# Cross-attention and routed FFN on eight cores: row maxima of the first token tile subtracted by matmuls on turned scores, those of the second by GpSimd

## The edit

Units 0 to 7 are no longer shifted before they are turned. VectorE writes the maxima of a quad of units (8 maxima for each token) into a 128x128 buffer as a rounded part and a rest (`split_max`), TensorE turns that buffer (`turn_max`), ScalarE copies it out (`keep_max`), and eight matmuls over 32 rows each, with weights of -1 in the rows of one head, add the negated maxima onto the four banks of turned scores (`less_max`), which are left open for it by `turn`. Only then do the exponentials of the quad run. Units 8 to 15 are shifted by GpSimd alone, both heads in one operation. VectorE and ScalarE shift nothing. The turned scores get four banks instead of two, and the two banks of the projections are now shared with the scores. From unit 4 on the scores are issued in pairs, and the lists of all engines are put in a new order; `low_weights(2)` stands ahead of `shift(8)` on GpSimd. An exponential always covers both heads of a unit.

```diff
-HEADS_ON = {"P": {"P": (0, 1)}, "A": {"A": (0, 1)}, "D": {"D": (0, 1)}, "S": {"A": (0,), "P": (1,)}, "T": {"D": (0,), "P": (1,)},
-            "U": {"A": (0,), "D": (1,)}}
-SHIFT_ON = "SPPAPDPDTTPPUPDP"
-EARLY = 2
+BY_MATMUL = 2
...
-        sco = sb("sco", [P, UNITS, 2, S])
+        masked = sb("masked", [P, UNITS, 2, S])
         mx = sb("mx", [P, UNITS, 2])
-        prob = sb("prob", [P, UNITS, 2, TT, P])
+        prob = sb("prob", [P, UNITS, TT, 2, P])
+        max_parts, max_rows = sb("max_parts", [P, BY_MATMUL, P], f32r), sb("max_rows", [P, BY_MATMUL, P], f32r)
+        row_of, less_row = sb("row_of", [P, 2]), sb("less_row", [P, 2, P], f32r)
...
-        ps_s, ps_t = [pb(f"ps_s{n}") for n in range(2)], [pb(f"ps_t{n}") for n in range(2)]
-        ps_o, ps_w = pb("ps_o"), pb("ps_w")
-        ps_chain = [pb(f"ps_chain{t}") for t in range(TT)]
-        score_banks = [*ps_s, ps_w]
-        ps_xn, ps_q = [ps_o[:, 0:P], ps_s[1][:, 0:P]], [ps_s[0][:, 0:P], ps_s[1][:, 0:P]]
-        ps_k, ps_v = ps_w[:, 0:S], ps_o[:, 0:TT * D]
-        ps_keys = ps_t
-        ps_queries = [ps_chain[0][:, 0:2 * P], ps_chain[1][:, 0:2 * P], ps_chain[1][:]]
-        gate_up_banks = [ps_s[1], ps_s[0], *ps_t]
-        turn_banks = [ps_w, ps_o]
+        score_banks = [pb(f"ps_s{n}") for n in range(3)]
+        ps_e = [pb(f"ps_e{r}") for r in range(PER_QUAD)]
+        ps_o = pb("ps_o")
+        ps_chain = score_banks[1:3]
+        ps_xn, ps_q = [ps_o[:, 0:P], score_banks[1][:, 0:P]], [score_banks[0][:, 0:P], score_banks[1][:, 0:P]]
+        ps_k, ps_v = ps_e[2][:, 0:S], ps_o[:, 0:TT * D]
+        ps_keys = ps_e[0:2]
+        ps_queries = [ps_e[3][:, 0:2 * P], ps_e[2][:, 0:2 * P], ps_e[3][:]]
+        gate_up_banks = [score_banks[0], *ps_e[0:3]]
+        turn_banks = [ps_e[3], ps_o]
...
-            def shift(u):
-                heads = shifted_heads("P", u)
-                at = slice(heads[0], heads[-1] + 1)
-                pool.wait_ge(maxed, maxed_before(u, heads[-1]))
-                nc.gpsimd.tensor_tensor(sco[:, u, at], sco[:, u, at], mx[:, u, at].unsqueeze(2).to_broadcast([P, len(heads), S]),
-                                        ALU.subtract).then_inc(shifted["P"], 1)
...
+            nc.gpsimd.memset(max_parts[:].bitcast(f32), 0.0).then_inc(parts_zeroed, 1)
...
+            def shift(u):
+                pool.wait_ge(maxed, maxed_before(u))
+                nc.gpsimd.tensor_tensor(masked[:, u], masked[:, u], mx[:, u].unsqueeze(2).to_broadcast([P, 2, S]), ALU.subtract)\
+                    .then_inc(shifted, 1)
...
-            shift(0)
-            shift(1)
-            shift(2)
-            shift(4)
             low_weights(0)
-            shift(6)
+            low_weights(1)
+            low_weights(2)
             shift(8)
             shift(9)
-            low_weights(1)
+            low_weights(3)
             shift(10)
             shift(11)
+            low_weights(4)
+            shift(12)
             shift(13)
-            low_weights(2)
+            shift(14)
             shift(15)
             rsqrt2(0)
-            low_weights(3)
-            low_weights(4)
             rsqrt2(1)
...
-            def scores(u):
-                groups, r = heads_of(u)
-                t, rows = tile_of(u), slice(r * ROWS, (r + 1) * ROWS)
-                if u >= 3:
-                    pe.wait_ge(maxed, maxed_before(u - 3))
-                for n, g in enumerate(groups):
+            def scores(*units):
+                for u in units:
+                    if u >= 3:
+                        pe.wait_ge(maxed, maxed_before(u - 3))
+                    if u < PAIRS and u % PER_QUAD == 0:
+                        pe.wait_ge(keys_ready[u // PER_QUAD], 1)
+                        pe.wait_ge(queries_ready[u // PER_QUAD], 1)
                     if u == PAIRS:
                         pe.wait_ge(queries_ready[2], 1)
-                    if u < PAIRS and r == 0:
-                        pe.wait_ge(keys_ready[g // 2], 1)
-                        pe.wait_ge(queries_ready[g // 2], 1)
-                    last = nc.tensor.matmul(score_banks[u % 3][:, n * S:(n + 1) * S], q_pack[rows, g, t * P:(t + 1) * P],
-                                            k_pack[rows, g, :], start=True, stop=True)
-                last.then_inc(scores_done, 1)
+                for n in range(2):
+                    for u in units:
+                        groups, r = heads_of(u)
+                        t, rows = tile_of(u), slice(r * ROWS, (r + 1) * ROWS)
+                        last = nc.tensor.matmul(score_banks[u % 3][:, n * S:(n + 1) * S], q_pack[rows, groups[n], t * P:(t + 1) * P],
+                                                k_pack[rows, groups[n], :], start=True, stop=True)
+                        if n == 1:
+                            last.then_inc(scores_done, 1)
...
             def turn(u):
-                for engine in HEADS_ON[SHIFT_ON[u]]:
-                    pe.wait_ge(shifted[engine], shifted_before(engine, u))
-                if u < 2:
-                    pe.wait_ge(keys_ready[u], 1)
+                kept = u // PER_QUAD < BY_MATMUL
+                if kept:
+                    pe.wait_ge(maxed, maxed_before(u))
                 else:
-                    pe.wait_ge(exps_done, u - 1)
+                    pe.wait_ge(shifted, u - PER_QUAD * BY_MATMUL + 1)
+                if u == 0:
+                    pe.wait_ge(keys_ready[0], 1)
+                elif u == 1:
+                    pe.wait_ge(keys_ready[1], 1)
+                elif u == 2:
+                    pe.wait_ge(queries_ready[1], 1)
+                elif u == 3:
+                    pe.wait_ge(queries_ready[2], 1)
+                else:
+                    pe.wait_ge(exps_done, u - PER_QUAD + 1)
+                for k in range(TT):
+                    for n in range(2):
+                        at = (k * 2 + n) * P
+                        last = nc.tensor.matmul(ps_e[u % PER_QUAD][:, at:at + P], masked[:, u, n, k * P:(k + 1) * P], ident[:],
+                                                start=(at == 0), stop=(at == 3 * P and not kept), is_transpose=True)
+                if not kept:
+                    last.then_inc(scored, 1)
+            def turn_max(q):
+                pe.wait_ge(max_split, q + 1)
+                if q == 0:
+                    pe.wait_ge(v_ready, 1)
+                else:
+                    pe.wait_ge(max_rows_ready, 1)
+                nc.tensor.transpose(ps_o[:, 0:P], max_parts[:, q, :].bitcast(f32), ident[:]).then_inc(max_turned, 1)
+            def less_max(q):
+                pe.wait_ge(max_rows_ready, q + 1)
+                if q == 0:
+                    pe.wait_ge(less_row_ready, 1)
+                for n in range(2):
+                    for r in range(PER_QUAD):
+                        rows = slice(r * ROWS, (r + 1) * ROWS)
+                        last = nc.tensor.matmul(ps_e[r][:].rearrange("p (k n s) -> p k n s", k=TT, n=2)[:, :, n, :], less_row[rows, n, :],
+                                                max_rows[rows, q, :].unsqueeze(1).to_broadcast([ROWS, TT, P]), start=False, stop=(n == 1))
+                        if n == 1:
+                            last.then_inc(scored, 1)
+            def weigh(q):
+                pe.wait_ge(exps_done, PER_QUAD * (q + 1))
+                if q == 0:
+                    pe.wait_ge(v_ready, 1)
+                if q + 1 < BY_MATMUL:
+                    pe.wait_ge(max_rows_ready, q + 2)
+                else:
+                    pe.wait_ge(o_kept, q)
...
             def turn_o(q):
                 t = q // 2
                 pe.wait_ge(o_kept, q + 1)
-                if q % 2 == 1:
+                if q % 2 == 0:
+                    pe.wait_ge(maxed, maxed_before(UNITS - 3 + t))
+                else:
...
             lay_keys(0)
             lay_queries(0)
             project_v()
-            scores(0)
-            scores(1)
-            scores(2)
+            scores(0, 1, 2)
             lay_keys(1)
             lay_queries(1)
+            turn(0)
             scores(3)
-            turn(0)
-            scores(4)
             lay_queries(2)
-            scores(5)
             turn(1)
-            scores(6)
+            scores(4, 5)
             turn(2)
-            scores(7)
             turn(3)
-            scores(8)
+            turn_max(0)
+            scores(6, 7)
+            less_max(0)
             turn(4)
-            scores(9)
-            weigh(0, range(PER_QUAD))
+            scores(8, 9)
             turn(5)
             turn(6)
+            scores(10, 11)
+            turn_max(1)
+            turn(7)
+            less_max(1)
+            weigh(0)
+            scores(12, 13)
+            turn(8)
+            turn(9)
+            turn(10)
+            scores(14, 15)
+            turn(11)
+            weigh(1)
             turn_o(0)
-            scores(10)
-            scores(11)
-            turn(7)
-            turn(8)
-            scores(12)
-            scores(13)
```

(160 more changed lines are left out.)

## The computation

```python
x = x + xattn(layernorm(x), ctx, ctx, mask)     # 16 heads of 8, 256 tokens, 256 keys
    # scores = (qh @ kh.T) / sqrt(8) + mask;  attn = softmax(scores);  out = (attn @ vh) @ w_o.T + b_o
h = layernorm(x)
x = h_residual + routed(h) + shared(h)          # h_residual is the x above
    # 16 experts of 64, 4 of them taken for each token (2 of 4 groups first), weights normalised, scale 2.5
    # each: (silu(h @ gate.T) * (h @ up.T)) @ down.T; the shared one has 128 hidden features
```

## Where the time went without the edit

| | |
|---|---|
| time, median of 3 runs | 56.76 us |
| the three runs | 52.87, 56.78, 56.76 us |
| span of the profiled execution, slowest core | 51.4 us (its own time is not given beside it) |
| spans of the eight cores | 51.0 to 51.4 us |
| mean granted TensorE clock | 0.997 on one core, 1.000 on seven |
| busy: PE, PEld, DVE, ACT, POOL | 46.0, 35.0, 37.9, 28.6, 23.8 us |
| chain that ended last, by engine | PE 59%, DVE 16%, DMA 9%, ACT 7% |

### Profiler output for the unedited kernel

The page is one execution under the profiler, slowest core; times in us unless marked ns, Lnnn a source line. Parts: engine busy times, 40 slices in busy tenths (PEclk is TensorE's granted clock), DMA queues, the critical chain, the costliest instruction groups (busy, mean ns, idle before and its releaser), DMA issues.

```text
span 51.4 us, 1163 instructions; the slowest of 8 cores (51.0 to 51.4 us)
## 1 busy us (share of the span) xinstructions
PE 46.0 (89%) x385; PEld 35.0 (68%) x385; DVE 37.9 (74%) x178; ACT 28.6 (56%) x68; POOL 23.8 (46%) x38
## 2 busy tenths in 40 slices
PE   3999789999999999999999769999979999989900
PEld 1334548786876778777779468895848889968900
DVE  1898644379997999999899936166999698987020
ACT  4700266236966974993889729069548649064200
POOL 4980550009934580799995589700046200280000
DMA  0593999981000000000000000000000000001001
GB/s 0 140 222 90 323 335 289 319 305 79 0 6 0 0 13 0 0 0 0 0 0 13 0 0 0 0 0 6 0 0 0 13 0 0 0 0 41 16 0 51
DMA packets 1158, 2.91 MB, mean 57 GB/s; under 512 B 128, under 2 KB 512, under 8 KB 1152
## 3 DMA queue, kind: packets, MB, share of 16 engines
q1 hardware_dynamic: 1152, 2.84, 19.6%
HBM read 2.70 MB, written 0.13 MB: 55 GB/s over the span
## 4 chain that ended last, share of the span: by engine, by line
PE 59%; DVE 16%; DMA 9%; ACT 7%; issue 4%; SPq 1%; DVEq 0%
PE ps_t L442 13%; DMA front_sb<-front 9%; PE ps_o L459 7%; PE ps_s L426 7%; PE ps_chain L553 7%; DVE sco L887 3%; DVE sco L880 3%; ACT L734 2%; PE ps_o L538 2%; PE ps_w L362 2%; PE ps_chain L390 2%; PE ps_w L538 2%; PE ps_chain L387 2%; PE ps_w L426 2%; ACT g_act L734 2%
## 5 line engine op out<-in xcount | busy, mean ns | idle before, releaser
L298 POOL TENSOR_TENSOR sco<-sco,mx 128x512 f32<-128x512 f32 (+1 forms) x11 | 10.2, 934 | 7.5 <-DVE mx L880 7.4
L703 ACT ACTIVATE prob<-ps_t 128x512 f32<-128x512 f32 (+1 forms) x18 | 9.5, 549 | 3.2 <-PE ps_t L442 3.0
L442 PE MATMUL ps_t<-ident,sco 128*128 128x128 f32 x64 | 9.8, 281 | 0.1
L880 DVE CUSTOM_DVE_ANT_0 sco<-ps_s,mid_sb 128x256 f32<-128x256 f32 x22 | 8.2, 417 | 1.2 <-PE ps_w L426 0.8
L442 PEld LDWEIGHTS ps_t<-ident,sco 128*128 128x128 f32 x64 | 6.9, 141 | 1.6 <-issue 0.8
L316 POOL TENSOR_TENSOR gate_up_low<-gate_up_t,gate_up_high 128x512 fp32r<-128x512 f32 (+1 forms) x5 | 5.8, 1176 | 1.3 <-ACT gate_up_high L722 1.3
L357 PE MATMUL ps_s<-zeros 128*128 128x512 bf16 (+1 forms) x14 | 5.2, 535 | 0.9 <-POOL zeros L276 0.9
L887 DVE TENSOR_SCALAR sco<-sco,mx 128x256 f32<-128x256 f32 x9 | 5.2, 610 | 0.0
L459 PE MATMUL ps_o<-prob,v_ext 128*32 128x128 f32 x128 | 5.1, 276 | 0.0
L324 POOL TENSOR_TENSOR hid_w<-hid,e_w 128x256 f32<-128x256 f32 x4 | 2.6, 670 | 5.2 <-DVE hid L1009 5.2
L553 PE MATMUL ps_chain<-down_t,hid_t 128*128 128x128 f32 x36 | 4.9, 275 | 0.0
(11 more groups left out here) (142 smaller groups left out, 98.8 us busy)
## 6 DMA issues: line engine op xcount, KB each, us to landing
gate_up_t<-w_gate_up SPq DMA_DIRECT2D x1, 768.0 KB, 8.8
down_t<-w_down SPq DMA_DIRECT2D x1, 576.0 KB, 9.8
mid_sb<-middle SPq DMA_DIRECT2D x1, 528.0 KB, 5.3
gate_up_t<-w_gate_up SPq DMA_DIRECT2D x1, 384.0 KB, 6.7
front_sb<-front SPq DMA_DIRECT2D x1, 257.0 KB, 4.4
x_in<-x SPq DMA_DIRECT2D x1, 128.0 KB, 2.1
out<-y_sb SPq DMA_DIRECT2D x2, 64.0 KB, 1.9
```

Source lines behind the costliest of these rows:

```text
L298: nc.gpsimd.tensor_tensor(sco[:, u, at], sco[:, u, at], mx[:, u, at].unsqueeze(2).to_broadcast([P, len(heads), S]), ALU.subtract).then_inc ...
L442: last = nc.tensor.transpose(ps_t[u % 2][:, at:at + P], sco[:, u, n, k * P:(k + 1) * P], ident[:])
L703: last = nc.scalar.activation(prob[:, u, at].rearrange("p n k s -> p (n k s)"), ps_t[u % 2][:, at.start * S:at.stop * S], ACT.Exp, scale=sign)
L880: nc.vector.tensor_tensor_reduce(out=sco[:, u, n, :], in0=score_banks[u % 3][:, n * S:(n + 1) * S], in1=mask_sb[:, t, :], scale=1.0, scala ...
```

## Forecast, written ahead of the run

No engine alone was taken to bound attention; new waits put GpSimd on the path, ending 5.7 us later. Added to the lowest earlier time, 52.87, that gave 58.6 us, 8 times in 10 between 56.5 and 60.8.

## On the chip

Change in run time: +13.3%.

| | before | after |
|---|---|---|
| median of all runs | 56.74 us | 60.06 us |
| all runs | 52.87, 56.78, 56.76, 56.73 us | 59.72, 60.8, 60.07, 60.05 us |
| ratio after / before, 95% interval | | 1.133 (1.125 to 1.142) |
| span of the slowest core | 51.4 us | 57.9 us (its run took 59.72 us) |
| mean granted TensorE clock | 0.997 to 1.000 | 0.909 on one core, 0.940 or 0.941 on seven |

The ratio stands higher than the medians suggest because it leaves out the runs in which some cores took longer at a lower granted clock (before near 56.7 us, with cores at 0.907, and the one of 60.8 after); without them the kernel before took 52.9 to 53.6 us in five runs here and beside the experiments, median 53.27, and the changed one 60.05, so the loss is about 6.8 us.

A forecast was written before the change was run, and what follows sets the result against it.

The forecast's parts named there:

- What bounds the attention before: Attention stage: no engine alone bounds the kernel; PE, DVE and the exponentials are close together, and GpSimd has slack.
- The wait of GpSimd for the third weight copy: GpSimd, second tile: third weight copy ends near 23.5 us, then `low_weights(2)` takes 1.3, so `shift(8)` starts at 24.8.
- Eight shifts and two weight parts, 10.9 us: GpSimd from 24.8 us: eight shifts of 1.04 and two weight parts of 1.29, ending about 35.6 instead of 29.9.
- What TensorE does behind it: Behind GpSimd's end, PE turns unit 15, projects, weighs quads 2 and 3; routing near 39.4 us instead of 33.23.
- The final sum: Whole kernel: 5.7 us over 52.87, the lowest time before, something being won back by earlier copies; 58.6 us.
- The strongest way to the other side: First-tile exponentials near 15 us, GpSimd shifting by 19, VectorE's lighter list shortening the rest: 52 us; no separate chance given.

## Looking back

### Why the prediction had the cause right and the size short

**Main cause of the outcome.** The changed kernel is slower, 60.05 us (59.7 to 60.8) against 53.27 (52.9 to 53.6), because GpSimd, which works through its list in order, has two weight parts, `low_weights(1)` and `low_weights(2)`, ahead of `shift(8)`, the first shift of the second token tile. The input of `low_weights(2)` comes from ScalarE behind exponential 5, and that behind the second matmul subtraction of maxima. The maxima of unit 8 were there at 18.75 us, the shift began at 23.46: in between, GpSimd was idle for 0.33 and 1.87 us and worked 1.28 and 1.23 us on the two parts. The eighth shift ended at 33.93 us instead of 29.91. With only GpSimd's list reordered, the shifts ahead of the low weights, the last shift ended at 29.87 and the kernel took 54.05 us. The trace agrees with the Trainium skill, PSUM — Partial Sum Buffer, section "Engine vs sequencer instructions", which says that the queues of ScalarE, VectorE and GpSimd are strictly first in, first out.

**Where the 6.8 us went**, by medians: 60.05 with the change; 58.7 with TensorE kept at full clock by matmuls of zeros, so 1.35 us for the clock; 54.05 with the shifts first, so 4.65 us for GpSimd's late end; 53.27 before, so 0.8 us for the rest, where the traces show the weighting of the third quad behind the last turn instead of ahead of it, and the last weighting waiting 0.55 us for its exponentials (argued, not tried).

**What bounds the attention before: read too evenly.** The prediction called TensorE, VectorE and the exponentials close together, with no engine alone as the bound. From 13 to 28 us of the kernel before TensorE was busy for 15.0 of 15 us, VectorE for 14.4 and ScalarE for 11.7. TensorE had nothing to spare, so waits put into its list there are not made up.

**The wait of GpSimd for the third weight copy: right, sized too long.** The prediction placed the first exponential near 17.2 us, the fifth (number 4) at 21.8, the end of the copy near 23.5 and the first shift at 24.8. Measured: 16.14, 20.56, 22.16 and 23.46. Nearly all of the difference is the first exponential, 1.06 us earlier than placed; the stretches behind it took 4.42, 1.60 and 1.30 us against 4.6, 1.7 and 1.3. The eight matmuls that subtract the maxima of a quad take only 0.51 us together.

**Eight shifts and two weight parts, 10.9 us: right to half a microsecond.** Measured 33.93 - 23.46 = 10.5. (24.8 + 10.9 is 35.7, which the prediction wrote as 35.6.) GpSimd's end was forecast 5.7 us later than before and came 4.0 later.

**What TensorE does behind it: the step that failed.** From GpSimd's last shift to the routing the prediction gave TensorE 3.8 us, worked out with its durations of before, where that stretch took 3.3 (29.91 to 33.23). It took 5.95 us (33.93 to 39.88). TensorE had waited 2.57 us ahead of the first shifted unit and 1.11 us ahead of the third, and its granted clock fell from 1.00 to 0.50, that is from 2.4 to 1.2 GHz: the four matmuls that turn a unit took 1.12 us instead of 0.59, a weighting 1.86 instead of 1.01. This agrees with the Trainium skill, TensorE: Matmul & The Clock Gate, section "What's actually happening", by which an idle TensorE falls to half clock. On one core of another kernel it fell with no such wait ahead of it, as told at the end. The clock was back at 1.00 in the stretch from 34 us on, but TensorE was behind by then and turned the last unit at 35.30. With matmuls of zeros in these waits the clock stayed at 1.00, the last unit was turned at 34.10, right behind its shift, the stretch to the routing took 4.5 us (34.04 to 38.55), and the kernel 58.7 us. So the term that the prediction put at nothing is the clock, 1.3 us. The 0.7 us between 3.8 and 4.5 are there at full clock too, and with the shifts first as well (29.87 to 34.31); the order of TensorE's list is the likely reason, as said above. That the routing was forecast near 39.4 us and began at 39.9 is luck: GpSimd was placed 1.7 us too late, and what follows it 2.2 us too short.

**The final sum: too small.** The routing was forecast 6.2 us later than before, but only 5.7 us were added to 52.87, because earlier copies were expected to win something back. The copies were earlier, and the low clock and the order behind the last shift took it again. The routing came 6.65 us later and the FFN behind it kept its length (18.0 us from there to the end, 18.2 before). 58.6 us was forecast, 60.06 measured, within the range of 56.5 to 60.8. The difference is 0.5 us for the routing, 0.5 for what was to be won back, and 0.4 because 52.87 was the lowest run of before and 53.27 a middle one. Against 56.74, the median of all runs before, the forecast is a loss of only 3%; it was counted from 52.87, as 11%, and the measured loss is 13.3%.

**The strongest way to the other side**, first exponentials near 15 us, GpSimd starting its shifts by 19 and ending level with before, and 52 us: not in the changed kernel. The reordered list gave GpSimd's part of it (19.36 and 29.87) with the first exponential at 16.68, and 54.05 us, so VectorE's lighter list did not shorten the rest.

### What to carry to other kernels

When work moves to an engine with an ordered list, look in that list for operations whose input comes late, and ask what stands behind them: here two weight parts that nobody needed yet held up eight shifts that TensorE was waiting for. When an engine on the path starts to wait, cost what follows at TensorE's other clock level too. A stage can have two limits of nearly the same length: halving the shifts alone won 0.9 us, keeping TensorE busy alone 1.3, both together 4.1 (60.05 to 55.93).

### What was not expected of the hardware

Busy work of no use paid: 20 matmuls of zeros in TensorE's waits won 1.3 us, and 15 won 3.2 us where the shifts were half as long. And the cores of one run do not share their clock: with the low weights first in the kernel before, cores with the same instructions ended at 52.4 us with a clock of 1.000 and at 58.3 us with 0.883 in the same run. A wait of 1.44 us left one of them at 1.00, and the same wait (1.45) was followed by 0.50 on another. On the slowest the clock was down to 0.50 from 16 to 19 us although TensorE was busy for 2.93 of 3 us from 10 to 13 and 3.00 of 3 from 13 on, so the clock also falls without a wait of TensorE ahead of it; what made it fall there is open. The changed kernel, whose waits are longer, had all eight cores between 0.909 and 0.941 in its profiled run.
